# Queries from raw tokens and centred weights, keys once per head: a new head of a gated cross-attention kernel

### Which function is being tuned?

```python
x = x + tanh(g_xattn[0]) * L0_xattn(layernorm(x), ctx, ctx, mask, Wq, Wk, Wv, Wu, bu)
x = x + tanh(g_ffn[0]) * L0_ffn(layernorm(x), Wg, W1, W2)      # top 2 of 8 experts
x = x + tanh(g_xattn[1]) * L1_xattn(layernorm(x), ctx, ...)    # cosine keys
x = x + tanh(g_ffn[1]) * L1_ffn(layernorm(x), kernel, ...)     # fp8 product

def L0_xattn(query, key, value, mask, Wq, Wk, Wv, Wu, bu):     # 16 heads of 8
    scale = 8 ** 0.25
    q = einsum('bsd,hdk->bhsk', query, Wq) / scale
    k = einsum('bsd,hdk->bhsk', key, Wk) / scale
    v = einsum('bsd,hdk->bhsk', value, Wv)
    scores = where(mask == 0, -1e9, einsum('bhsk,bhtk->bhst', q, k))
    return heads_joined(softmax(scores) @ v) @ Wu + bu
```

### What was edited?

- Keys: one product per head row (128 x 154) with the plain weights, split into a high (ScalarE) and a low part (VectorE); eight f16 matmuls with 0/1 matrices (`copies`) then lay them out in the 32 rows of each head. ScalarE evacuates groups 0 and 1, VectorE groups 2 and 3.
- Key blocks: VectorE copies the front halves (groups 0 and 1) and the first back block; GpSimd copies the other three back blocks. GpSimd zeroes `kdiag`, VectorE no longer does.
- Queries: the raw tokens are turned at once; a product with a centring matrix takes the mean out of the weights instead of out of the tokens. The 128 query columns have tokens on partitions; the factor 1/deviation is applied at evacuation, where they are split into high and low parts with the 32-row layout as columns; then each group is turned on TensorE in f16 and evacuated again.
- The load of the first weights is cut in two: `wq0` on ScalarE's queue, `wv0` on SyncE's, third there.
- The order of the steps, the PSUM places and the waits follow; short matmuls on zeros (`fill`) are set between TensorE's steps.

```diff
         ident = sb("ident", [P, P], F32)
-        first_sb = sb("first_sb", [P, FIRST_N], F32)
+        wq0 = sb("wq0", [P, P], F32)
+        wv0 = sb("wv0", [P, P], F32)
...
+        col_less_row = sb("col_less_row", [P, ROWS], I32)
+        copies = sb("copies", [P, 2, P], F16)
...
-        k_hi = sb("k_hi", [P, NG, T], F16)
+        k_hi = sb("k_hi", [P, T], F16)
+        k_lo = sb("k_lo", [P, T], F16)
         k_st = sb("k_st", [P, NG, T], F16)
...
+        ROWB, VB, V1B, SCB, QB, AVB, TB, UPB, DOWNB = 0, 6, 2, 4, (5, 7), (6, 3), 7, 0, (7, 6)
+        KB, XB, WQB, CTXB = 6, 5, 4, 5
+        QFRONTB, QBACKB = (4, 5), (3, 7)
+        K_PLAIN, K_LOW = range(2)
+        IN_PARTS = {K_PLAIN: slice(0, 2), K_LOW: slice(2, 3)}
+        Q_HIGH, Q_LOW = slice(0, 3, 2), 1
...
 
         ORDER = {
             "tensor": listed("""
-                warm:7:9 kx xn0_t vx xn0_t:1 q q:0:1 q:1 row kc row:0:1 z cen max row:0:2 row:0:3 sc sc:0:1 row:1
+                warm:7:9 kx x_t fill:7:2 wq fill:7:2 k_cp fill:7:6 q q:1 vx fill:0:2 q_t fill:0:5 row q_t:1
+                row:0:1 kc cen z max row:0:2 row:0:3 sc sc:0:1 row:1
...
             "vector": listed("""
-                norm0 mask rq xn0 xn0:1 k_rows k_dve k_dve:0:1 q k_dve:0:2 vr q:0:1 row row:0:1 q:1 max row:0:2
+                norm0 k_lo mask rq k_back k_f k_f:0:1 q_lo k_f:0:2 k_f:0:3 q_lo:1 q_back row
+                row:0:1 k_b:0:0 max vr row:0:2
...
             "scalar": listed("""
-                wk wq idents kx xn0_t xn0_t:1 vhi q k_act:0:3 q:0:1 q:1 kc gates z cen sc sc:0:1 w_up w_up:0:1
+                idents k_hi x_t wq k_front q_hi q_hi:1 q_front q_both:1 kc cen vhi z gates sc sc:0:1 w_up w_up:0:1
...
             "gpsimd": listed("""
-                ident norm0 centre bias x_bu sums bias:1 bias_r zred w_lo w_lo:0:1 w_lo:0:2 norm1 w_gate w_fp8
+                ident centre zeros norm0 bias bias:1 sums k_b:0:1 k_b:0:2 k_b:0:3 x_bu bias_r zred w_lo w_lo:0:1 w_lo:0:2 norm1 w_gate w_fp8
...
+            sp.dma_start(wv0[:, :], w_v[:, :]).then_inc(wv0_in, 16)
...
+                nc.gpsimd.memset(kdiag[:, :, :, :].rearrange("p g j t -> p (g j t)").bitcast(F32), 0.0
+                                 ).then_inc(kdiag_zero, 1)
+                nc.gpsimd.memset(v_col[:], 0.0)
+                nc.gpsimd.memset(bias_rest[:], 0.0)
+                nc.gpsimd.memset(one_col[:], 0.0).then_inc(pool_zeros, 1)
...
+            def key_blocks_back(_, j):
+                if j == 1:
+                    pool.wait_ge(pool_zeros, 2)
+                    pool.wait_ge(k_back_set, 1)
+                r = slice(ROWS * j, ROWS * j + ROWS)
+                nc.gpsimd.tensor_copy(kdiag[r, 2:NG, j, :], k_st[r, 2:NG, :]).then_inc(k_pool_rest, 1)
+                pool.wait_ge(k_pool_rest, j)
...
+            def keys_high(*_):
+                act.wait_ge(k_mm, 1)
+                nc.scalar.activation(k_hi[:, :], ps[:, KB, 0:T], ACT.Copy, scale=QK_SCALE).then_inc(k_hi_set, 1)
...
+                act.wait_ge(k_copied, 1)
+                nc.scalar.activation(k_st[:, 0:2, :], ps[:, ROWB:ROWB + 2, 0:T], ACT.Identity, bias=cst("one")
+                                     ).then_inc(k_front_set, 1)
...
-                nc.scalar.activation(q_rows(q_hi, s, k), q_place(s, k), ACT.Copy).then_inc(q_hi_set[s], 1)
+            def copy_x(*_):
+                act.wait_ge(x_tr, 1)
+                nc.scalar.activation(x_t[:, :, :].rearrange("p s q -> p (s q)"), ps[:, XB, 0:ST * P], ACT.Copy
+                                     ).then_inc(x_t_set, 1)
+            def centred_query_weights(*_):
+                act.wait_ge(wq0_mm, 1)
+                nc.scalar.activation(wq0_c[:, :], ps[:, WQB, 0:P], ACT.Copy, scale=QK_SCALE).then_inc(wq0_set, 1)
+            def queries_high(s, _):
+                act.wait_ge(q_mm[s], 1)
+                act.wait_ge(kept_set, 1)
+                act.wait_ge(parts_zero, 1)
+                dst = q_parts[:, s, :, :].rearrange("p g c -> p (g c)")
+                nc.scalar.activation(in_parts(dst, Q_HIGH),
+                                     q_place(s).rearrange("p (b k) -> p b k", k=DK).unsqueeze(2).broadcast_to(
+                                         [P, H, 2, DK]), ACT.Copy, scale=rstd_q[:, s:s + 1]).then_inc(q_hi_set[s], 1)
+            def front_queries(s, _):
+                act.wait_ge(q_turned[s], 1)
+                nc.scalar.activation(qst[:, s, 0:2, :].rearrange("p g q -> p (g q)"),
+                                     bank(QFRONTB[s]).bitcast(F16)[:, 0:2 * P], ACT.Copy).then_inc(q_front[s], 1)
+            def all_queries(s, _):
+                front_queries(s, _)
+                act.wait_ge(q_turned[s], 2)
+                nc.scalar.activation(qst[:, s, 2:NG, :].rearrange("p g q -> p (g q)"),
+                                     bank(QBACKB[s]).bitcast(F16)[:, 0:2 * P], ACT.Copy).then_inc(q_back[s], 1)
...
 
                 dve.wait_ge(k_hi_set, 1)
-                nc.vector.scalar_tensor_tensor(out=k_st[:, :, :], in0=k_hi[:, :, :], scalar=cst("k_part"),
-                                               in1=quarters(ROWB), op0=ALU.mult, op1=ALU.add).then_inc(k_st_set, 1)
+                nc.vector.scalar_tensor_tensor(out=k_lo[:, :], in0=ps[:, KB, 0:T], scalar=QK_SCALE, in1=k_hi[:, :],
+                                               op0=ALU.mult, op1=ALU.subtract).then_inc(k_lo_set, 1)
+            def back_keys(*_):
+                dve.wait_ge(k_copied, 1)
+                nc.vector.tensor_scalar(k_st[:, 2:NG, :], ps[:, ROWB + 2:ROWB + NG, 0:T], cst("one"), None, ALU.add
+                                        ).then_inc(k_back_set, 1)
 
             def rest_values(*_):
...
+            def key_blocks_front(_, j):
+                if j == 0:
+                    dve.wait_ge(k_front_set, 1)
+                    dve.wait_ge(kdiag_zero, 1)
                 r = slice(ROWS * j, ROWS * j + ROWS)
-                nc.vector.tensor_copy(kdiag[r, :, j, :], k_st[r, :, :]).then_inc(k_ready, 1)
+                nc.vector.tensor_copy(kdiag[r, 0:2, j, :], k_st[r, 0:2, :]).then_inc(k_ready, 1)
+            def key_blocks_back(_, j):
+                dve.wait_ge(k_back_set, 1)
+                r = slice(ROWS * j, ROWS * j + ROWS)
+                nc.vector.tensor_copy(kdiag[r, 2:NG, j, :], k_st[r, 2:NG, :]).then_inc(k_rest, 1)
 
             def mask_kept(*_):
...
-            def query_norm(s, _):
-                scale(0, s, x_sb[:, s, :], xn[:, 0, s, :], rstd_q[:, s:s + 1])
+                nc.vector.scalar_tensor_tensor(out=rstd_q[:, :], in0=any_kept[:, :], scalar=0.0, in1=rstd[:, 0, :],
+                                               op0=ALU.is_gt, op1=ALU.mult).then_inc(kept_set, 1)
 
...
-                nc.vector.scalar_tensor_tensor(out=q_rows(qst, s, k), in0=q_rows(q_hi, s, k), scalar=cst("q_part"),
-                                               in1=q_place(s, k), op0=ALU.mult, op1=ALU.add
-                                               ).then_inc(q_ready[s], 1)
+            def queries_low(s, _):
+                dve.wait_ge(q_hi_set[s], 1)
+                dst = q_parts[:, s, :, :].rearrange("p g c -> p (g c)")
+                nc.vector.scalar_tensor_tensor(out=in_parts(dst, Q_LOW),
+                                               in0=q_place(s).rearrange("p (b k) -> p b k", k=DK),
+                                               scalar=rstd_q[:, s:s + 1], in1=in_parts(dst, 0),
+                                               op0=ALU.mult, op1=ALU.subtract).then_inc(q_lo_set[s], 1)
+            def back_queries(s, _):
+                dve.wait_ge(q_turned[s], 2)
+                nc.vector.tensor_copy(qst[:, s, 2:NG, :].rearrange("p g q -> p (g q)"),
+                                      bank(QBACKB[s]).bitcast(F16)[:, 0:2 * P]).then_inc(q_back[s], 1)
 
             def row_max(s, g):
                 dve.wait_ge(row_mm[s], g + 1)
                 nc.vector.tensor_reduce(neg_max[:, s, g, :].rearrange("p (j r) -> p j r", r=ROWS)[:, :, MROW],
...
+            settled(nc.vector.memset(copies[:, :, :].rearrange("p n c -> p (n c)").bitcast(F32), 0.0))
+            dve.wait_ge(diag_set, 1)
+            settled(nc.vector.tensor_scalar(col_less_row[:, :], diag[:, 0:ROWS], ROWS - 1, None, ALU.bitwise_and))
+            for n in (K_PLAIN, K_LOW):
+                dst = copies[:, n, :].rearrange("p (j r k) -> p j r k", j=HG, k=DK)[:, :, IN_PARTS[n], :]
+                src = col_less_row[:, :].rearrange("p (j k) -> p j k", k=DK).unsqueeze(2).broadcast_to(
+                    [P, HG, dst.shape[2], DK])
+                nc.vector.tensor_scalar(dst, src, 0.0, 1.0, ALU.is_equal, ALU.mult).then_inc(copies_set, 1)
             settled(nc.vector.memset(neg_max[:, :, :, :].rearrange("p s g q -> p (s g q)").bitcast(F32), 0.0))
             run("vector", {"norm0": norm0, "mask": mask_kept, 
-                 "rq": query_scale, "xn0": query_norm, "vr": rest_values, "k_rows": key_rows, "k_dve": key_blocks,
...
```

(150 more changed lines are left out.)

92 lines of the change are left out of this document (37 added, 55 removed).

### What did one profiled run look like?

The page is one execution under the profiler, slowest core; times in us unless marked ns, Lnnn a source line. Parts: engine busy times, 40 slices in busy tenths (PEclk is TensorE's granted clock), DMA queues, the critical chain, the costliest instruction groups (busy, mean ns, idle before and its releaser), DMA issues.

```text
span 54.4 us, 1467 instructions; the slowest of 8 cores (53.3 to 54.4 us)
## 1 busy us (share of the span) xinstructions
PE 47.8 (88%) x544; PEld 35.3 (65%) x544; DVE 37.3 (69%) x120; ACT 30.4 (56%) x70; POOL 24.5 (45%) x54
## 2 busy tenths in 40 slices
PE   4999989797999999999999999999999795997400
PEld 2334949565667667766779999999998571533000
DVE  2816829989898265963595678589968858877740
ACT  0723686944099739897699476407479223334300
POOL 5963850009988899716349040000390042272200
PEclk9999999999999999999999999999999999999999
DMA  0399679998200000000000000000000000000011
GB/s 0 58 313 209 129 240 327 337 331 325 85 12 0 0 0 0 12 0 0 0 0 12 6 0 6 0 0 12 0 6 0 0 0 0 0 0 0 0 48 48
DMA packets 1591, 3.42 MB, mean 63 GB/s; under 512 B 176, under 2 KB 1200, under 8 KB 1328
## 3 DMA queue, kind: packets, MB, share of 16 engines
q1 hardware_dynamic: 1296, 3.05, 19.3%
q10 hardware_dynamic: 288, 0.28, 1.6%
HBM read 3.20 MB, written 0.13 MB: 61 GB/s over the span
## 4 chain that ended last, share of the span: by engine, by line
PE 63%; DVE 15%; DMA 7%; ACT 5%; issue 4%; POOL 1%; DVEq 0%; ACTq 0%
PE ps L1087 12%; PE ps L1023 9%; DMA ctx_wk_sb<-ctx_wk 7%; PE ps L954 4%; PE ps L991 4%; PE ps L885 4%; PE ps L957 4%; PE ps L1069 4%; PE ps L1070 3%; PE ps L996 3%; PE ps L1071 3%; DVE acc L782 3%; DVE kdiag L679 2%; DVE k_st L664 2%; ACT k_hi L461 1%
## 5 line engine op out<-in xcount | busy, mean ns | idle before, releaser
L364 POOL TENSOR_TENSOR rstd<-mv,half_neg 128x1 f32<-128x1 f32 (+1 forms) x7 | 4.1, 582 | 15.8 <-DVE mv L645 15.7
L1143 PE MATMUL ps<-const-float32-0.0 128*128 128x512 bf16 x26 | 8.3, 466 | 0.8 <-PEq L1218 0.8
L1087 PE MATMUL ps<-w_sb,h_sb 128*128 128x128 f32 x64 | 8.4, 279 | 0.0
L547 ACT ACTIVATE probs<-ps 128x512 f32<-128x512 f32 x10 | 5.6, 596 | 4.0 <-PE ps L996 3.6
L1087 PEld LDWEIGHTS ps<-w_sb,h_sb 128*128 128x128 f32 x64 | 7.6, 192 | 0.2 <-issue 0.2
L710 DVE TENSOR_REDUCE neg_max<-ps 128x4 f16<-128x616 f32 x8 | 6.3, 803 | 0.8 <-PE ps L957 0.7
L782 DVE SCALAR_TENSOR_TENSOR acc<-ps,wx,acc 128x128 f32<-128x128 f32 x14 | 4.9, 351 | 1.6 <-PE ps L1087 1.1
L572 ACT ACTIVATE h_sb<-ps 128x512 f32<-128x512 f32 x8 | 4.7, 592 | 2.2 <-PE ps L1071 2.1
L1069 PE MATMUL ps<-xn_hi,w_hi 128*128 128x128 f16 x32 | 5.7, 219 | 0.0
L1071 PE MATMUL ps<-xn_hi,w_lo 128*128 128x128 f16 x32 | 5.7, 219 | 0.0
L1070 PE MATMUL ps<-xn_lo,w_hi 128*128 128x128 f16 x32 | 5.7, 219 | 0.0
(11 more groups left out here) (191 smaller groups left out, 110.5 us busy)
## 6 DMA issues: line engine op xcount, KB each, us to landing
w_sb<-w SPq DMA_DIRECT2D x2, 1024.0 KB, 10.9
rest_sb<-w_rest SPq DMA_DIRECT2D x1, 263.5 KB, 6.9
ctxw_sb<-w_ctx SPq DMA_DIRECT2D x1, 193.0 KB, 5.0
mask_sb<-mask SPq DMA_DIRECT2D x1, 154.0 KB, 4.2
ctx_wk_sb<-ctx_wk ACTq DMA_DIRECT2D x1, 148.5 KB, 3.5
x_sb<-x SPq DMA_DIRECT2D x1, 128.0 KB, 3.3
first_sb<-w_first ACTq DMA_DIRECT2D x1, 128.0 KB, 4.4
out<-x SPq DMA_DIRECT2D x2, 64.0 KB, 1.6
```

The costliest lines, as they stand in the source:

```text
L547: nc.scalar.activation(probs[:, s, u, :], bank(SCB + n % 2), ACT.Exp).then_inc(probs_ready, 1)
L1087: last = nc.tensor.matmul(down_place(s, e), h_sb[:, s, 2 * e + c, :], w2_sb[:, 2 * e + c, :], start=(c == 0), stop=(c == 1))
L1143: nc.tensor.matmul(bank(idle), zero.broadcast_to([P, P]), zero.broadcast_to([P, 4 * P]), start=True, stop=True)
```

### What were the times without the change?

| | |
|---|---|
| time, median of 3 runs | 56.22 us (55.93 to 56.31) |
| the profiled execution's own time | 56.22 us |
| its span, slowest core (core 5) | 54.4 us (cores 53.3 to 54.4) |
| mean granted TensorE clock by core | 0.981 to 1.000 |
| busy: PE, DVE, ACT, POOL | 47.8, 37.3, 30.4, 24.5 us |
| chain that ended last, by engine | PE 63%, DVE 15%, DMA 7%, ACT 5% |

### What was predicted before the run?

One latency chain was taken to set the pace in the kernel's head: row scores start near 9.2 us, 1.3 us earlier, about 0.2 us is given back, sum 1.1 us less. Predicted 55.1 us, range 54.4 to 56.0.

### Faster or slower?

Run time went down by 1.3%.

The changed kernel takes 55.47 us (55.42 to 55.50), the kernel before 56.23 us (55.93 to 56.31) beside it: ratio 0.987 (0.984 to 0.990), 0.76 us less.

The account below looks back on a forecast made before the run.

Parts of the forecast that it names:

- an earlier start passes through: From 13.1 to 28 us TensorE has no gap, so an earlier start of the row scores passes through whole.
- the give-back: Context projections ahead of the first turn of the maxima now wait for the second tile's queries, about 0.2 us.
- one chain: Kernel's head: one latency chain sets the pace: key-weight spread 0.53 us, product 2.10, high part 0.78, stacked parts 0.87.
- up to the copies: Head: product from near 4.9 us, about 0.5; high and low parts end near 6.2; eight copies some 0.8, to 7.0.
- behind the copies: Wider stack (0.5), query product, parts, transposes, evacuation: about 2.2 us, partly beside the key blocks; row scores near 9.2.
- GpSimd's block copies stay off the path: Three copies end near 11 us, wanted near 12.2; strongest slower case: well over 1 us each, 56.8 us; slower 0.07.

### Why the prediction held, and where a step of it missed

The forecast was 55.1 us (54.4 to 56.0), faster; measured were 55.47 us, 0.76 us less, ratio 0.987 (0.984 to 0.990).

**The main cause.** The head of the kernel became shorter, above all in TensorE's order: eighteen f32 passes left it, six of the key product and twelve of the query products. The first row scores, which all of the attention follows, start 1.05 us sooner in the mean of the cores (9.02 against 10.07) and 0.96 on the latest (9.55 against 10.51). Either set of passes is worth the whole gain in the changed kernel: with the six key passes alone put back it took 56.48 us and the latest start was 10.65; with the twelve query passes alone put back 56.95 us and 10.57. The kernel before took 56.24 us beside them. These two runs show that the passes are on the path of the changed kernel. In the kernel before, the key passes held up the keys on three cores only, the slowest among them; what the narrower evacuations, the weights that are no longer spread and the load cut in two are worth by themselves was not tried.

**Right: an earlier start passes through.** It was said that TensorE has no gap from 13.1 to 28 us and that an earlier start therefore passes through whole. The span less the start of the row scores is nearly one number on all eight cores of a kernel, 43.87 to 43.95 us before and 44.05 to 44.10 after, whatever a core's start (8.43 to 9.55 us after). It held behind 28 us too, where TensorE has gaps (busy 21.6 of 26 us before).

**Right for the wrong reason: the give-back.** It was put at 0.2 us, for context projections that wait for the second tile's queries. It measures 0.17 us (44.08 against 43.91 us from the first row scores to the end). On the slowest cores the turn of the maxima comes 2.76 us after the first row scores, where it came after 2.59. But the first projection starts without a wait as soon as the bias product ahead of it ends, the second tile's front queries having been evacuated before. What is new in that stretch is TensorE's turn of those queries, 0.22 us. Two other waits cancel: TensorE now idles 0.53 us while the features are evacuated, which the second row group covered before, and it no longer idles 0.56 us for the evacuation of the second projection ahead of the turn. That the 0.22 us are the give-back is read from the chains and was not tried alone. With the second projection moved behind the turn of the maxima only 0.07 us came back, as VectorE's maxima then set the turn.

**Missed: one chain.** The prediction took one chain of the keys to set the pace: spread, product, high part, stacked parts, each waiting for the one before. That is what the slowest core's chain showed, and it is so on three of the eight cores. On the other five the high part starts 0.67 to 0.84 us after the key product has ended, behind the spread of the query weights on ScalarE, which waits for the first weights to land. TensorE's own list, with the mask, the scaled tokens and sixteen query passes in it, ends 0.23 to 0.36 us ahead of the row scores. With the key half of the change alone the kernel did not gain in either of two orders: in one the row scores started at 10.84 us in the mean, in the other at 9.55, but with 1.3 us more behind them (57.03 us against 56.24). With the query half alone it took 56.95 us against 56.63. In the orders that were tried the halves only pay together: turning raw tokens takes the query products off the mask and the deviation, which come in at the evacuation (on the slowest core they are there at 6.63 us, and the evacuation starts at 7.67), and the narrow products shorten both.

**Missed in size, and hidden by luck: up to the copies.** High and low parts of the keys ended at 5.96 us (6.2 said) and the eight copies took 0.24 us (0.8 said). But the copies ended at 6.89 us, near the 7.0 said, because they started only at 6.58: TensorE's own turned tokens, centred weights and matmuls on zeros, which the sum leaves out, stood ahead of them, with the centred weights alone at 0.56 us. On the other cores the copies follow the low part after 0.14 to 0.39 us, not 0.62. Two misses cancel here.

**Missed in size: behind the copies.** From their end to the row scores 2.2 us was allowed, on the ground that part of it runs beside the key blocks; 2.66 passed (6.89 to 9.55). It does not run beside them: VectorE makes the back half of the stack (0.54 us), two blocks (0.57), the queries' low part (0.35) and two more blocks (0.74) one after another, from 6.95 to 9.29 us, and the row scores start 0.26 us later, on all eight cores. The queries' own path, through the turn and a 0.39 us evacuation, ends at the same moment (9.32 us). That made the start 9.55 us instead of 9.2, and the gain 0.76 us instead of 1.1.

**Right: GpSimd's block copies stay off the path.** They took 0.44 us each, not "well over 1 us", and ended at 10.20 us, 2.2 us before the third row group.

### What carries over to other kernels?

Read the chain of more than the slowest core before naming the one that sets the pace: several rows of waits of one length look like one, and here neither half of the change alone gave anything. For the wait that ends last, look at how long before it each of its releasers ended, on every core; a gap that is the same on all eight (here 0.26 us behind VectorE's block copy) names it. Count the steps of every engine's list, also those that only stand in the way: the prediction left out three of TensorE's (turned tokens, centred weights, matmuls on zeros). One f32 product (0.51 us) with eight f16 copy matmuls behind it (0.24 us) took less than a product per copy (2.10 us). Where the rest of the kernel has no slack, "span less start of the stage" is a better measure than the time: it was the same to 0.2 us or better on all cores and split each experiment into head and rest.

### What did the runs show of the hardware?

- Of one kernel and one step, cores differ in TensorE's speed at the start. The eight key passes of 154 columns took 1.3 us on five cores of the kernel before and 2.1 us on two. They follow each other every 0.13 us at the one speed and every 0.26 us at the other: the higher and the lower of the two clock levels (2.4 and 1.2 GHz), though the matmuls on zeros ahead were the same. The profile's granted clock reads 1.00 in both. By the Trainium skill (TensorE: Matmul & The Clock Gate, "What's actually happening") the chip's look at the activity runs freely and does not start with the kernel; the cores of this trace agree, with speeds changing at different steps (on core 1 at the third key pass, 5.2 us; on core 5 at the seventh, 6.5 us).
- In the kernel with the key half alone TensorE was busy 1.54 of 2.00 us, with f32 query passes behind waits; then one core went on at a granted clock of 0.50 for 2 us, and twelve passes took 2.51 us instead of 1.53. The kernel without matmuls on zeros, as idle in places (1.57 of 2.40 us busy), kept 1.00. What separates the two was not found out.
- Eight f16 matmuls of 32 rows and 154 columns took 0.24 us together on the chain, 0.03 each, where a full-height f16 pass of 308 columns takes 0.13. They lie in four groups of 32 rows. The Trainium skill (TensorE: Matmul & The Clock Gate, "Part 3: Packing small matmuls — row/col tiling") says that matmuls in different row groups run at the same time; the trace agrees, with four starting within 0.01 us at 6.58 us.
- TensorE's row scores start 0.26 us after VectorE's last block copy where that wait ends last (all cores before and after), but 0.06 us after ScalarE's evacuation of the queries where that one does (all cores of the query half alone). Why the two differ is open.
